# Sixteen rows of every eighth gathered tile fetched by SyncE

## The edit

In the relational layers GpSimd's gather of the eighth tile of each half (tiles 7 and 15 of a turn) covers 112 rows. SyncE fetches the other 16 rows by single-row transfers: it waits for the sum that frees the half, reads 16 source numbers into registers in two batches of eight, issues 16 transfers and then the load of the 16 numbers of the next turn. PE also waits for these transfers ahead of the tile. In the first two relational layers this stands between the loads of the source list. ACT's inner loop over the tags of the first mean layer is unrolled.

```diff
+LENT = 16
...
+            def lent_sources(h, i):
+                sp.dma_start(lent_i[:, h, :], src[bass.ds((i * RING + (HALF * h + HALF - 1)) * D + (D - LENT), LENT)]
+                             .rearrange("(o e) -> o e", o=1)).then_inc(lent_in[h], 16)
+            def lent_opened():
+                for h in range(2):
+                    lent_sources(h, 0)
+            def lent_rows(l, i, p):
+                r = REL_BEFORE[l]
+                k = count(P, p, r, i)
+                listed, turns = sp.snap(k * 16 + P * (16 * r) + p * 16 + 16), sp.snap(k + 1)
+                for h in range(2):
+                    sp.wait_ge(lent_in[h], listed)
+                    apart(sp)
+                    sp.wait_ge(summed[2 * h + 1], turns)
+                    apart(sp)
+                    for part_of in range(0, LENT, 8):
+                        _, sources = nc.values_load_multi_w_load_instructions(
+                            lent_i[0:1, h, part_of:part_of + 8], engines=[SP], min_val=0, max_val=N_NODES - 1,
+                            skip_runtime_bounds_check_because="sources are numbers of nodes")
+                        for e in range(8):
+                            sp.dma_start(rows_in[D - LENT + part_of + e:D - LENT + part_of + e + 1, HALF * h + HALF - 1, :],
+                                         (x if l == 0 else tables[(l - 1) % 2])[bass.ds(sources[e], 1), :]).then_inc(lent_landed[h], 16)
+                    lent_sources(h, i + 1)
+            def lent_closed(l, p):
+                listed = sp.snap((P * REL_BEFORE[l] + p) * (16 * TURNS + 16) + (16 * TURNS + 16))
+                for h in range(2):
+                    sp.wait_ge(lent_in[h], listed)
+                    apart(sp)
+            def lent_passes(l):
+                with sp.If(more > 0):
+                    with sp.Fori(0, more) as p:
+                        lent_opened()
+                        with sp.Fori(0, TURNS) as i:
+                            lent_rows(l, i, p)
+                        lent_closed(l, p)
+            def lent_turns(l):
+                if l:
+                    for j in range(2):
+                        sp.wait_ge(rows_dma[j], 16 * dma_before(l, j) + 16)
+                lent_passes(l)
+                lent_opened()
+                with sp.Fori(0, TURNS) as i:
+                    lent_rows(l, i, more)
+                lent_closed(l, more)
+            lent_passes(0)
+            lent_opened()
+            lent_rows(0, 0, more)
...
-            with sp.Fori(0, 2 * TURNS) as n:
-                for h in range(2):
-                    sp.wait_ge(bucket_used[h], n + 1)
-                    load_flat(bucket_flat, bucket_of, bucket_in, h, n * HALF + HALF // 2 * h)
+            for l in range(2):
+                if l:
+                    for j in range(2):
+                        sp.wait_ge(rows_dma[j], 16 * dma_before(l, j) + 16)
+                    lent_passes(l)
+                    lent_opened()
+                    lent_rows(l, 0, more)
+                with sp.Fori(0, TURNS) as i:
+                    n = sp.snap(i + l * TURNS)
+                    for h in range(2):
+                        sp.wait_ge(bucket_used[h], n + 1)
+                        load_flat(bucket_flat, bucket_of, bucket_in, h, n * HALF + HALF // 2 * h)
+                    with sp.If(i < TURNS - 1):
+                        lent_rows(l, nc.s_assert_within(i + 1, min_val=1, max_val=TURNS - 1,
+                                                        skip_runtime_bounds_check_because="the condition above"), more)
+                lent_closed(l, more)
             for h in range(2):
                 sp.wait_ge(bucket_used[h], 2 * TURNS + 1)
-            P = sp.value_load(passes[0:1, 0:1], min_val=1, max_val=MAX_PASSES)
-            l = [x["kind"] for x in LAYERS].index(MEAN)
+            lent_turns(2)
+            l = MEAN_BEFORE.index(1) - 1
...
+            lent_turns(4)
+            lent_turns(5)
...
                             for s in range(HALF * h, HALF * (h + 1)):
+                                held_by = D - LENT if s % HALF == HALF - 1 else D
                                 nc.gpsimd.indirect_dma_start(
-                                    out=rows_in[:, s, :], out_offset=None, in_=rows_of[:, :],
-                                    in_offset=bass.IndirectOffsetOnAxis(ap=srcT_i[:, i * RING + s:i * RING + s + 1], axis=0),
+                                    out=rows_in[0:held_by, s, :], out_offset=None, in_=rows_of[:, :],
+                                    in_offset=bass.IndirectOffsetOnAxis(ap=srcT_i[0:held_by, i * RING + s:i * RING + s + 1], axis=0),
                                 ).then_inc(gathered[s], 16)
...
-                                with act.Fori(0, TURNS // CHUNKS) as u:
+                                for u in range(TURNS // CHUNKS):
...
                                     pe.wait_ge(gathered[4 * q + t], i * 16 + (GATHER_PASS * r + 16))
+                                    if 4 * q + t in (HALF - 1, RING - 1):
+                                        pe.wait_ge(lent_landed[h], k * (16 * LENT) + 16 * LENT)
                                     last = nc.tensor.matmul(SUM[q % 2][:, t * KEYS:(t + 1) * KEYS], rows_in[:, 4 * q + t, :],
                                                             onehot[:, 4 * q + t, :], start=True, stop=True)
```

More of the change, by code:

```diff
@@ L223, in build @@
         span_i = sb("span_i", [1, 2], I32)
+        lent_i = sb("lent_i", [1, 2, LENT], I32)
         ident = sb("ident", [128, 128])
@@ L326, in build @@
         gathered = [sem(f"gathered{s}") for s in range(RING)]
+        lent_in = [sem(f"lent_in{h}") for h in range(2)]
+        lent_landed = [sem(f"lent_landed{h}") for h in range(2)]
         onehot_ready = [sem(f"onehot_ready{q}") for q in range(4)]
@@ L421, in _ @@
                 sp.dma_start(xT[:, c * CHUNK:c_end * CHUNK], x_cols[:, c * CHUNK:c_end * CHUNK]).then_inc(x_in[n], 16)
+            sp.wait_ge(passes_set, 1)
+            P = sp.value_load(passes[0:1, 0:1], min_val=1, max_val=MAX_PASSES)
+            more = sp.value_load(passes[0:1, 1:2], min_val=0, max_val=MAX_PASSES - 1)
+            def lent_sources(h, i):
+                sp.dma_start(lent_i[:, h, :], src[bass.ds((i * RING + (HALF * h + HALF - 1)) * D + (D - LENT), LENT)]
+                             .rearrange("(o e) -> o e", o=1)).then_inc(lent_in[h], 16)
```

## What the kernel has to compute

```python
hs = h[src]
c = coef[etype]
m = c[:, 0:1] * (hs @ bases[0])
for b in range(1, bases.shape[0]):
    m = m + c[:, b:b + 1] * (hs @ bases[b])
agg = jax.ops.segment_sum(m, dst, num_segments=h.shape[0])
return agg + h @ loopw + bias
...
xt = jnp.einsum('nd,rde->rne', x, W)
msg = xt[rel, src]
agg = jax.ops.segment_sum(msg, dst, num_segments=x.shape[0])
return jax.nn.relu(agg + x @ SW + b)
```

## The kernel as it stood

| what | value |
|---|---|
| median of three runs | 8016.19 us |
| the profiled execution's own time | 8020.33 us |
| its span in the trace | 8018.5 us |
| PE busy | 5355.1 us (67%) |
| GpSimd (POOL) busy | 5720.1 us (71%) |
| DVE busy | 3329.7 us (42%) |
| ACT busy | 827.0 us (10%) |
| POOL's share of the chain that ended last | 63%, of it 45% on line 584 |
| "issue" in that chain | 25% |
| mean share of the DMA queue of GpSimd (q0) | 17.8% |

### One profiled run, no edit

The page is one execution under the profiler, slowest core; times in us unless marked ns, Lnnn a source line. Parts: engine busy times, 40 slices in busy tenths (PEclk is TensorE's granted clock), DMA queues, the critical chain, the costliest instruction groups (busy, mean ns, idle before and its releaser), DMA issues.

```text
span 8018.5 us, 102705 instructions
## 1 busy us (share of the span) xinstructions
PE 5355.1 (67%) x26002; PEld 4719.3 (59%) x26003; DVE 3329.7 (42%) x8914; ACT 827.0 (10%) x1790; POOL 5720.1 (71%) x6265
## 2 busy tenths in 40 slices
PE   7777777777776666677677676666677667644444
PEld 5666667666655555576676665565656666533333
DVE  5544454445456665644444552222222233312222
ACT  1111111111111111000000001111111111100000
POOL 6777767777677777577777116777767777677776
PEclk7777776677776777655555777777777777755555
DMA  3222222222211222122222541222221222212221
GB/s 107 75 75 74 75 72 73 73 75 75 72 49 51 53 53 54 52 65 65 65 65 63 154 137 53 55 55 55 56 53 53 56 55 55 54 53 57 56 55 53
DMA packets 324365, 531.02 MB, mean 66 GB/s; under 512 B 116072, under 2 KB 179733, under 8 KB 323925
## 3 DMA queue, kind: packets, MB, share of 16 engines
q0 software_dynamic: 186496, 383.17, 17.8%
q1 hardware_dynamic: 89185, 119.37, 5.3%
q10 hardware_dynamic: 48500, 26.51, 1.1%
HBM read 448.44 MB, written 80.14 MB: 66 GB/s over the span
## 4 chain that ended last, share of the span: by engine, by line
POOL 63%; issue 25%; PE 6%; DVE 3%; DMA 2%; DVEq 0%; POOLq 0%; ACT 0%; SPq 0%; ACTq 0%
POOL ring L584 45%; POOL ring L567 10%; POOL sorted_rows L535 9%; PE msg L936 3%; PE sum L850 1%; PE msg L857 1%; PE lin L778 1%; DMA ring<-h_table,edges_i 1%; DMA sorted_rows<-ring,pos_i 1%; DVE acc L1292 0%; DVE rows L1430 0%; DVE run L1198 0%; DVE run L1195 0%; DVE starts_of L1201 0%; DVE onehot L1280 0%
## 5 line engine op out<-in xcount | busy, mean ns | idle before, releaser
L584 POOL DMA_INDIRECT ring<-h_table,edges_i x3328 | 3229.3, 970 | 1105.6 <-issue 1087.8
L850 PE MATMUL sum<-onehot,ring 128*128 128x128 f32 x8320 | 1742.9, 344 | 1133.3 <-DMA ring<-h_table,edges_i 771.9
L850 PEld LDWEIGHTS sum<-onehot,ring 128*128 128x128 f32 x8320 | 1381.0, 237 | 1457.0 <-DMA ring<-h_table,edges_i 920.1
L1142 DVE TENSOR_TENSOR acc<-msg,acc 128x16 f32 x4160 | 728.8, 175 | 2712.8 <-PE msg L857 2224.8
L857 PE MATMUL msg<-work,mix_w 128*128 128x128 f32 x4992 | 1058.9, 399 | 273.4 <-ACT work L662 270.8
L857 PEld LDWEIGHTS msg<-work,mix_w 128*128 128x128 f32 x4992 | 983.7, 302 | 346.8 <-issue 338.3
L662 ACT ACTIVATE work<-sum 128x512 f32<-128x512 f32 x1040 | 620.9, 597 | 3846.7 <-PE sum L850 3784.0
L584 POOL DMA_INDIRECT ring<-in_x_dram,edges_i x832 | 817.7, 983 | 275.0 <-issue 267.6
L535 POOL DMA_INDIRECT sorted_rows<-ring,pos_i x832 | 808.5, 972 | 273.0 <-issue 245.0
L567 POOL DMA_INDIRECT ring<-h_table,pos_i x832 | 786.9, 946 | 277.0 <-issue 276.7
L857 PE MATMUL msg<-work,rel_w 128*128 128x128 f32 x3328 | 737.6, 411 | 182.3 <-ACT work L662 181.5
(11 more groups left out here) (192 smaller groups left out, 3104.4 us busy)
## 6 DMA issues: line engine op xcount, KB each, us to landing
ring<-sorted_rows SPq DMA_DIRECT2D x208, 260.0 KB, 3.0
ring<-h_table,edges_i POOLq DMA_INDIRECT x3328, 2.5
edges_i<-bucket_flat SPq DMA_DIRECT2D x208, 208.0 KB
h_table<-rows ACTq DMA_DIRECT2D x78, 256.0 KB, 2.4
ring<-in_x_dram,edges_i POOLq DMA_INDIRECT x832, 2.5
ring<-h_table SPq DMA_DIRECT2D x832, 8.0 KB
sorted_rows<-ring,pos_i POOLq DMA_INDIRECT x832
ring<-h_table,pos_i POOLq DMA_INDIRECT x832, 2.5
```

The costliest lines, as they stand in the source:

```text
L584: nc.gpsimd.indirect_dma_start(out=rows_in[:, s, :], out_offset=None, in_=rows_of[:, :], in_offset=bass.IndirectOffsetOnAxis(ap=srcT_i[:, ...
L850: last = nc.tensor.matmul(SUM[q % 2][:, t * KEYS:(t + 1) * KEYS], rows_in[:, 4 * q + t, :], onehot[:, 4 * q + t, :], start=True, stop=True)
L1142: nc.vector.tensor_tensor(acc[:, at], MSG[h][:, s * WIN:(s + 1) * WIN], acc[:, at], ALU.add).then_inc(added, 1)
```

## A guess before measuring

GpSimd bounds the relational layers before; with the change SyncE was to, at 24.4 us per turn against 20.0 us, adding 1,144 us, less a little, about +1,080 us. Predicted: 9,100 us, range 8,700 to 9,400 us.

## Timing with the edit

The edit hardly moved the run time (+0.46%).

The changed kernel takes 8044.9 us (median of 13 runs, 8027.37 to 8053.25) against 8015.69 us (13 runs) before: ratio 1.0046, 95% interval 1.0032 to 1.0059. It is slower by about 29 us. The prediction was 9,100 us.

What follows compares the result with a forecast made beforehand.

Steps and rivals of the forecast that it cites:

- a turn costs SyncE 24.4 us, more than GpSimd's 20.0 us: Relational layers: transfers, register loads and index loads sum to 24.4 us per turn, so SyncE, not GpSimd, sets the pace.
- The 32 transfers: SyncE's single-row transfers per turn, priced at 0.50 us each from its own transfers with a start read from memory.
- The four batches of eight register loads: SyncE's register loads per turn, about 1.8 us each, from the 1.96 us between an issue's end and a first transfer.
- +1,080 us: Five relational layers: +4 us per turn, about +5 us in the first two, 1,144 us less a little for longer turns.
- this way out: Most of the 1.96 us is wait, SyncE's turn stays under 20 us and hides behind GpSimd: about 7,960 us.
- the two shortened gathers save 0.12 us each, 62 us in all: GpSimd, relational layers: if busy time follows rows, 0.24 us saved per turn over 260 turns, 62 us at best.

## Review

### Why the forecast of 9,100 us was wrong

- **Step: a turn costs SyncE 24.4 us, more than GpSimd's 20.0 us. Wrong, and it is the step that failed.** The mechanism exists: with 32 rows instead of 16 left to SyncE the kernel took 11897.39 us, SyncE held 58% of the chain that ended last and turns took 34.8 us in the last relational layer. But at 16 rows SyncE's own work is 9.2 us per half, 18.4 us per turn, in the last relational layer, under GpSimd's 20.1 us, and in the second relational layer about 19.8 us of a turn of 21.0 us. GpSimd's idle time before its gathers stayed the same (1381.5 us after, 1380.6 us before). Two terms were too large. The 32 transfers were put at 0.50 us each, the pitch of transfers of 16 rows; single-row transfers stand 0.41 us apart, since one is busy 0.225 us on SyncE and not 0.316 us: 13.3 us and not 16. The four batches of eight register loads were put at 1.8 us each, 7.2 us in all, from a stretch that held more than the loads. The second batch of a half lies between two groups of eight transfers, which stand only 0.98 us apart, 0.8 us more than any two transfers. The first lies behind the wait for the sum: 2.29 us pass on average from the load before it to its first transfer, of which 0.83 us is wait and some 1.46 us is left. That makes about 4.5 us for the four. The threshold lay 18% below the estimate, so an estimate too high by a third turned "hidden" into "+1,080 us". The forecast named this way out, that most of the stretch is a wait and the transfers hide behind GpSimd. It gave it little chance, and at 7,960 us it too rested on the next step.

- **Step: the two shortened gathers save 0.12 us each, 62 us in all. Wrong.** In the kernels with SyncE's transfers a gather is busy 0.95 us for 128 rows, 0.93 us for 112 and 0.92 us for 96 (medians). The 520 shortened gathers save about 520 x 0.02 = 10 us. With all 4,160 gathers at 112 rows, and the other rows left out, the kernel took 7920.43 us, ratio 0.9901, where a cost by rows would have taken 500 us off; its gathers have a median of 0.93 us.

- **Main cause of the measured +29 us: the loads of the source list for DVE's ranking come too late in the first two relational layers.** SyncE issues them behind 32 single-row transfers, and DVE waits 451.9 us for them (3.9 us before). That wait alone costs nothing that GpSimd's idle time shows. But it moves DVE's two scans against GpSimd's gathers. A gather that starts under the first scan ends 0.76 us (median) behind that scan's end, as the 1.89 us gather that began at 1529.73 us under a scan begun at 1529.59 us. Before, 65 gathers in the 104 ranking turns were held so, 13 of them to over 1.8 us; after, 87 were, 48 of them to over 1.8 us. The gathers under scans are some 32 us longer in sum, and the two layers 36 us. With the same loads issued between the transfers of the two halves and all else unchanged, the wait fell to 25.5 us, the two layers from 1095.8 and 1087.7 to 1076.1 and 1075.6 us, and the kernel took 8016.19 us, level with the kernel before (ratio 1.0009, 0.9992 to 1.0027, below the changed kernel's 1.0032 to 1.0059). That 32 of the 36 us come back by the order alone shows the cause of the loss in these layers. That the shift of the scans is the link between wait and time is read from the traces; no run moved the scans by themselves.

  The Trainium skill's page SBUF — State Buffer, section "SBUF: two separate sides", says that a DVE operation with two SBUF inputs and a GpSimd operation that reads SBUF exclude each other from a shared port pair for the whole instruction. By this rule the first scan would hold the gather, and the trace agrees in that the gather's end follows the scan's end at a nearly constant 0.76 us. For the second scan it agrees in part only: that scan takes its usual 1.28 us while the held gather goes on beside it, so the two do not exclude each other for whole instructions, but the next gather, which starts 0.25 us before the second scan ends, again ends 0.76 us behind it.

- **The rival, that the traffic of the single-row transfers slows the gathers, is not what made the first two layers longer.** The kernel with the other order has all of that traffic and, like the changed one, ACT's unrolled loop, and is level. With the change in the last three relational layers alone, the first two were back at 1078.9 and 1068.1 us (1075.9 and 1071.3 before).

- **What stays open.** In every kernel in which SyncE fetches rows, gathers of 128 rows have a median of 0.95 to 0.96 us in the last two relational layers instead of 0.94 us, 5 to 7 us per layer. The gather of the last mean layer is longer by the same 0.01 us (955 against 946 ns mean) where no row is fetched by SyncE at all, so the traffic alone does not explain it; the cause was not looked for. It is as large as all that the shorter gathers save. The whole time also contains the first mean layer, which took 1480 to 1532 us in the traces of these kernels (1541 us with 32 rows for SyncE), with and without the change; no run separates what ACT's unrolled loop does there.

### What to carry to other kernels

Price a stream of small transfers by transfers of the same size and the same surroundings, and where the sum stands near the pace of the engine that it must hide behind, give the range both ends: here about 18 us of SyncE's work against 20 us of GpSimd's was hidden, and turns of 34 to 36 us took the kernel to 11897.39 us. Don't expect an indirect gather of 96 to 128 rows to get much cheaper with its rows. When work is added to a queue that also serves another consumer, look at what is queued behind it: put the load that someone waits for first.

### What the runs showed of the hardware

- The time of an indirect gather on GpSimd hardly depends on its rows between 96 and 128: 0.94 to 0.95, 0.93 and 0.92 us for 128, 112 and 96, besides 0.30 us of issue. With 112 rows everywhere the DMA queue of GpSimd moved 349.09 MB instead of 383.17 MB, in the same 186,496 packets.
- A transfer's issue on SyncE does depend on it: 0.225 us for one row, 0.316 us for 16, with about 0.18 us between the end of one and the start of the next in both cases.
- DVE's scans (1.28 us, 104 x 512, both inputs in SBUF) hold a gather that starts under the first of a pair, so that it ends 0.76 us (median) behind that scan; one that starts 0.25 us before the end of the second ends 0.76 us behind that one. A shift of the scans by under a microsecond decides between no loss and 0.94 us for the gather they meet.
